# One decoder layer on one core: SyncE's place for a unit's transposed maxima within a slot

## The chip, the cores and the metric

The kernel runs on 1 core of one Trainium2 chip. The metric is device microseconds of one execution, as the median of several runs; lower is better.

## The reference, cut to what matters

64 sequences of 64 tokens with 128 features go through one decoder layer with a norm after each part: self-attention (16 heads of 8 features, no mask), cross-attention to a second input with rotary positions and a causal window, and a mixture of experts.

```python
x = layernorm(x + attn(x))                 # softmax(q k^T / sqrt(8)) v, 16 heads
x = layernorm(x + xattn(x, ctx, ctx))      # the same with rope, biases and a causal window of 64
x = layernorm(x + moe(x))                  # top 2 of 8 experts (silu), one gated shared expert
```

The softmax needs, for every query and head, the largest score, so that exp(score - max) stays in range. It is these maxima that the change is about.

## The kernel before, in words

**Tiles and units.** The 4096 tokens are cut into 8 groups of 512 (8 sequences), kept as 4 tiles of 128 tokens. A unit is one attention of one group: ("A", n) is the self-attention of group n, ("B", n) its cross-attention. The list of units (lines 54 to 62) is A0 A1 A2 B0 A3 B1 A4 B2 A5 B3 A6 B4 A7 B5 B6 B7, numbered 0 to 15.

**Slots.** The whole program is a loop over slots s from -2 to 18, written out in the same order on every engine. In slot s three units are at work: u = unit(s) is finished (scores in transposed order, exponentials, context, output projection), v = unit(s+1) has its scores made for the maxima alone, and w = unit(s+2) has q and k projected, split into a high and a low half in 16 bits, and sent on. The experts of group n follow in the two slots after its B unit. late(i) is true for units 2 and 15 only: there the projection of w comes at the end of the slot, and SyncE's order differs.

**How q and k reach the scores.** TensorE's projections leave q and k with one row per feature. To put many heads into one matmul they are stacked anew: SyncE spills the halves to a scratch in HBM (`spill`, lines 243 to 251: two DMAs of 256 and 128 KB) and reads them back into two shapes: rows (`stack_rows`, one DMA of 384 KB) and blocks (`stack_blocks`, for A four DMAs of 96 KB, for B two of 192 KB). The scores for the maxima (`half_scores` called by `scores`) take q in rows and k in blocks; `stack_for_scores` sends these two. The transposed scores (`t_scores`) take k in rows and q in blocks; `stack_for_t` sends these. So the stacks for the scores of w are read in slot s+1, and the stacks for its transposed scores in slot s+2. Each of these functions first waits for the spill to have landed and for the scores of the unit before of the same kind to be done with the tile.

**How the maxima travel.** In slot s VectorE reduces the scores of v to negated maxima (line 935), TensorE transposes them (`turn_maxima`, line 535) into the side bank, ScalarE copies that bank to neg_max_t (line 758, after line 778), and SyncE's `maxima` (lines 293 to 298) sends these 16 KB into one row of the q blocks by a DMA within SBUF (line 298). In slot s+1 TensorE's first transposed scores of that unit wait for this DMA (line 542).

**Order on TensorE at the start of a slot** (lines 668 to 687): the first projection of w, then for each tile t the transposed scores of u, the context of the tile before, and the scores of v; after tile 0 the second projection of w, where w is an A unit. TensorE works strictly in this order.

**Order on SyncE in a slot** (lines 300 to 332), the one list that the change touches:

```python
load_input(*after)                            # the input of unit s+3
if late(s + 2) and v: maxima(*v)
if w:
    spill(first); stack_for_scores(first)     # A: q then k; B: k then q
    spill(second); stack_for_scores(second)
    if not (v and v[0] == a):                 # not where v and w are of one kind
        stack_for_t(first); stack_for_t(second)
if v and not late(s + 2): maxima(*v)
```

After that come the load of xn (line 328) and the store of a finished group (line 332). All DMAs of the kernel are issued by SyncE onto one queue. GpSimd and ScalarE issue none.

Of the kernel before, what the change touches and what calls it, by code (L numbers as in the profile page):

```python
# [64 lines left out]
def unit(s):  # L65
    return UNITS[s] if 0 <= s < NU else None


def values_at(i):

    if not unit(i):
        return None
    same = i > 0 and UNITS[i - 1][0] == UNITS[i][0]
    return i - 1 if same else i - 2


def late(i):

    if not unit(i):
        return False  # L80
    earlier = [j for j in range(i) if UNITS[j][0] == UNITS[i][0]]
    return bool(earlier) and values_at(earlier[-1]) > i - 3
# [10 lines left out]
def normed_at(s):  # L93

    return experts_at(s - 1)[1]


def decoder_layer(nc, x, x_t, ctx_t, weights, router, row_consts, v_biases, biases, c_ident, c_masks,
                  c_den_ones, c_spread, out):
    ctx = ExitStack()  # L100
    with ctx:
# [133 lines left out]
        def _(sp):  # L235

            def load_input(a, n):
                if n > 0:
                    sp.wait_ge(in_split[a], n)
                sp.dma_start((xt if a == "A" else ct)[:], (x_t if a == "A" else ctx_t)[n])\  # L240
                  .then_inc(in_loaded[a], 16)

            def spill(a, n, part):
                count = 2 * n + (1 if (part == "q") == (a == "A") else 2)
                step, low = (1, 2) if part == "q" else (2, 1)
                slots = scratch[part + a].rearrange("s p t -> p s t")
                sp.wait_ge(hi_ready[a], count)
                sp.dma_start(slots[:, 0:step + 1:step], split[part + a][:, 0:1].to_broadcast([P, 2, G]))\
                  .then_inc(spilled[part + a], 16)
                sp.wait_ge(split_ready[a], count)  # L250
                sp.dma_start(slots[:, low], split[part + a][:, 1]).then_inc(spilled[part + a], 16)

            def stack_rows(a, part):

                rows, done = (q_rows, scores_stacked) if part == "q" else (k_rows, t_stacked)
                n_r, first = HEADS_IN[a], FIRST[a]
                src = scratch[part + a].rearrange("s (e g) t -> (s e) g t", g=H // n_r)
                sp.dma_start(rows[a][first:first + 3 * DH * n_r], src).then_inc(done[a], 16)

            def stack_blocks(a, part):  # L260

                blocks, done = (q_block, t_stacked) if part == "q" else (k_block, scores_stacked)
                n_r, first = HEADS_IN[a], FIRST[a]
                src = scratch[part + a].rearrange("s (d r g) t -> r (s d) g t", r=n_r, d=DH)
                for r in range(n_r):
                    sp.dma_start(blocks[a][first + r:first + 3 * DH * n_r:n_r, r], src[r]).then_inc(done[a], 16)  # L266

            def stack_for_scores(a, n, part):

                if n > 0:  # L270
                    sp.wait_ge(scores_written[a], 8 * n)
                sp.wait_ge(spilled[part + a], 32 * n + 32)
                if part == "q":
                    stack_rows(a, "q")
                else:
                    stack_blocks(a, "k")

            def stack_for_t(a, n, part):

                if n > 0:  # L280
                    sp.wait_ge(t_written[a], 8 * n)
                sp.wait_ge(spilled[part + a], 32 * n + 32)
                if part == "q":
                    stack_blocks(a, "q")
                else:
                    stack_rows(a, "k")

            def free_scratch(a, n):
                if n > 0:
                    sp.wait_ge(scores_stacked[a], STACK[a] * n)  # L290
                    sp.wait_ge(t_stacked[a], STACK[a] * n)

            def maxima(a, n):
                sp.wait_ge(max_t_ready[a], n + 1)
                if n > 0:
                    sp.wait_ge(t_written[a], 8 * n)
                row = q_block[a][MAX_ROW[a]:MAX_ROW[a] + 1].rearrange("p r g t -> p (r g) t")
                sp.dma_start(row, neg_max_t[a][:]).then_inc(max_stacked[a], 16)

            def slot(s):  # L300
                u, v, w, after = unit(s), unit(s + 1), unit(s + 2), unit(s + 3)
                if after:
                    load_input(*after)
                if u and v and u[0] == v[0]:
                    stack_for_t(*v, "q")
                    stack_for_t(*v, "k")
                if late(s + 2) and v:
                    maxima(*v)
                if w:
                    a, n = w  # L310
                    first, second = ("q", "k") if a == "A" else ("k", "q")
                    free_scratch(a, n)
                    spill(a, n, first)
                    if n == 0:
                        sp.wait_ge(zeroed[a], ZERO_FILLS[a])
                    stack_for_scores(a, n, first)
                    spill(a, n, second)
                    stack_for_scores(a, n, second)
                    if not (v and v[0] == a):
                        stack_for_t(a, n, first)  # L320
                        stack_for_t(a, n, second)
                if v and not late(s + 2):
                    maxima(*v)
                if v and v[0] == "A":
                    n = v[1]
                    if n > 0:
                        sp.wait_ge(res_ready["A"], n)
                    sp.dma_start(xn[:], x[n]).then_inc(xn_in, 16)
                done = normed_at(s)
                if done is not None:  # L330
                    sp.wait_ge(normed["C"], done + 1)
                    sp.dma_start(out[done], moe[:, done % 2]).then_inc(stored, 16)
# [7 lines left out]
            for dst, src in ((rows3, row_consts), (v_bias, v_biases), (den_ones, c_den_ones), (spread, c_spread)):  # L340
                sp.dma_start(dst[:], src).then_inc(loaded, 16)
            slot(-2)
            sp.dma_start(wo[:], weights[:, W_OA:NW]).then_inc(wo_in, 16)
            sp.dma_start(rw[:], router).then_inc(experts_in, 16)
            sp.dma_start(raw_1, weights[:, W_1:W_2]).then_inc(experts_in, 16)
            sp.dma_start(w2[:], weights[:, W_2:W_OA]).then_inc(experts_in, 16)
            for s in range(FIRST_SLOT + 1, LAST_SLOT + 1):
                slot(s)
# [893 lines left out]
```

## Time and profile before

| | |
|---|---|
| time before, median of 3 runs | 502.02 us (501.85 to 506.1) |
| the profiled execution's own time | 503.48 us |
| its span | 501.7 us |
| busy: TensorE matmul, VectorE, ScalarE, GpSimd | 388.8, 334.3, 224.6, 164.3 us |
| mean granted TensorE clock | 0.937 of full |
| share of the ending chain: TensorE, VectorE, "issue", DMA, GpSimd | 58, 15, 12, 6, 5% |

The span is the time between the first and the last instruction of that one execution. The chain is followed back from the last instruction to what released each step; "issue" is time in which an engine stood without a releaser that the profile can name. In a timeline row, the bracket at the end gives the idle time before the instruction.

### The profile page before, as it was taken

Reading aid. Unit: us, or ns where it says so; the run is one execution under the profiler, and the core shown is the slowest. Engines: PE = TensorE matmul, PEld = TensorE weight load, DVE = VectorE, ACT = ScalarE, POOL = GpSimd, SP = SyncE. Lnnn points to the kernel's source line nnn. Section 1 sums busy time; section 2 is a strip of 40 time slices with the busy share of each in tenths; the row PEclk is TensorE's granted clock in tenths of the full one; section 3 lists DMA queues with packets and bytes.
Section 4 is the critical chain, followed back from the end, with each engine's and each line's share of the span. In section 5 each row is a group of like instructions: output and inputs, shape, how many; then the busy total and the mean of one; then the engine's idle time right before and its main releaser. Section 6 shows DMA issues by size and latency. Waiting matters only on the chain.

```text
span 501.7 us, 18151 instructions
## 1 busy us (share of the span) xinstructions
PE 388.8 (78%) x7780; PEld 291.3 (58%) x7780; DVE 334.3 (67%) x938; ACT 224.6 (45%) x400; POOL 164.3 (33%) x163
## 2 busy tenths in 40 slices
PE   2353639609873999999979998899989848989692
PEld 0123425506652777676758676767667537777472
DVE  6794445405551786888677867686887546858974
ACT  2201424404441656555555556556546434653430
POOL 9600052230542053235322533252443242202213
PEclk9999868868995999999998999899999988999997
DMA  5484231583247406741655165326341242100001
GB/s 154 141 254 125 67 122 49 154 174 121 65 129 169 139 16 151 176 144 34 143 156 142 34 143 153 108 68 142 96 119 39 51 106 55 36 5 2 22 1 42
DMA packets 26592, 50.75 MB, mean 101 GB/s; under 512 B 3984, under 2 KB 17040, under 8 KB 24976
## 3 DMA queue, kind: packets, MB, share of 16 engines
q1 hardware_dynamic: 26512, 49.59, 37.7%
q8 instruction: 61, 1.00, 0.9%
q14 instruction: 19, 0.16, 0.1%
HBM read 34.63 MB, written 14.68 MB: 98 GB/s over the span
## 4 chain that ended last, share of the span: by engine, by line
PE 58%; DVE 15%; issue 12%; DMA 6%; POOL 5%; ACT 2%; SPq 2%; POOLq 0%; DVEq 0%; ACTq 0%
PE bank L515 12%; PE bank L619 9%; PE bank L558 6%; PE bank L451 5%; PE bank L567 5%; PE bank L587 5%; PE bank L453 4%; PE bank L452 4%; DVE moe L1047 3%; DVE stats L958 2%; SPq L266 2%; PE bank L506 2%; DMA scratch_qA<-split_qA 2%; DMA scratch_kA<-split_kA 1%; PE bank L577 1%
## 5 line engine op out<-in xcount | busy, mean ns | idle before, releaser
L769 ACT ACTIVATE probs<-bank 128x512 f32<-128x512 f32 x128 | 69.5, 596 | 90.1 <-PE bank L515 88.8
L1047 DVE SCALAR_TENSOR_TENSOR moe<-bank,gate,moe 128x128 f32<-128x128 f32 x256 | 71.8, 343 | 14.0 <-PE bank L619 13.2
L619 PEld LDWEIGHTS bank<-w,act_h 128*128 128x128 f32 x576 | 72.2, 191 | 12.0 <-ACT act_h L788 5.5
L619 PE MATMUL bank<-w,act_h 128*128 128x128 f32 x576 | 75.7, 279 | 3.4 <-ACT act_h L788 3.2
L788 ACT ACTIVATE act_h<-bank 128x512 f32<-128x512 f32 x72 | 41.6, 592 | 67.9 <-PE bank L453 67.4
L935 DVE TENSOR_REDUCE neg_maxB<-bank 128x8 f16<-128x512 f32 x64 | 41.3, 689 | 44.0 <-PE bank L515 44.0
L567 PE MATMUL bank<-probs,den_ones 128*32 128x64 f32 x2048 | 56.0, 226 | 3.1 <-issue 3.1
L935 DVE TENSOR_REDUCE neg_maxA<-bank 128x8 f16<-128x512 f32 x64 | 41.0, 687 | 24.6 <-PE bank L515 24.5
L515 PE MATMUL bank<-q_blockA,k_rowsA 128*64 128x256 f16 x256 | 22.8, 304 | 35.1 <-issue 25.5
L567 PEld LDWEIGHTS bank<-probs,den_ones 128*32 128x32 f32 x2048 | 41.2, 115 | 3.9 <-issue 3.7
L515 PEld LDWEIGHTS bank<-q_blockA,k_rowsA 128*64 128x64 f16 x256 | 13.6, 120 | 46.8 <-issue 44.6
L359 POOL TENSOR_TENSOR ct<-ct 128x512 f16<-128x512 f32 x8 | 9.3, 1158 | 82.1 <-ACT ct L726 82.1
L587 PE MATMUL bank<-wo,ctx_s 128*64 128x128 f32 x512 | 34.1, 290 | 2.1 <-DVE ctx_s L951 2.0
L587 PEld LDWEIGHTS bank<-wo,ctx_s 128*64 128x64 f32 x512 | 30.1, 146 | 5.1 <-DVE ctx_s L951 2.9
L781 ACT ACT_TABLE_LOAD x25 | 32.1, 1283 | 0.4
L451 PE MATMUL bank<-x2t,w 128*128 128x512 f16 x80 | 30.6, 382 | 0.0
L453 PE MATMUL bank<-x2t,w 128*128 128x512 f16 x80 | 30.3, 379 | 0.0
L452 PE MATMUL bank<-x2t,w 128*128 128x512 f16 x80 | 30.3, 379 | 0.0
L515 PE MATMUL bank<-k_blockB,q_rowsB 128*64 128x128 f16 x512 | 23.4, 238 | 8.8 <-DMA q_rowsB<-scratch_qB 5.9
L365 POOL TENSOR_TENSOR rope_sum<-roped 128x512 f32<-128x512 f32 x16 | 20.3, 1270 | 26.0 <-DVE roped L915 26.0
L558 PE MATMUL bank<-probs,v_blockA 128*32 128x64 f32 x1024 | 28.8, 233 | 0.0
L359 POOL TENSOR_TENSOR xt<-xt 128x512 f16<-128x512 f32 x7 | 8.1, 1157 | 62.5 <-ACT xt L726 62.4
(161 smaller groups left out, 804.7 us busy)
## 6 DMA issues: line engine op xcount, KB each, us to landing
q_rowsA<-scratch_qA SPq DMA_DIRECT2D x8, 384.0 KB
k_blockA<-scratch_kA SPq DMA_DIRECT2D x32, 96.0 KB
q_blockA<-scratch_qA SPq DMA_DIRECT2D x32, 96.0 KB
k_rowsA<-scratch_kA SPq DMA_DIRECT2D x8, 384.0 KB
k_blockB<-scratch_kB SPq DMA_DIRECT2D x16, 192.0 KB
q_rowsB<-scratch_qB SPq DMA_DIRECT2D x8, 384.0 KB
k_rowsB<-scratch_kB SPq DMA_DIRECT2D x8, 384.0 KB
q_blockB<-scratch_qB SPq DMA_DIRECT2D x16, 192.0 KB
```

The source lines that it names most:

```text
L451: pe.matmul(dst, weights16[:, 0, slot, :], moving16[:, 0, :], start=True, stop=False)
L452: pe.matmul(dst, weights16[:, 0, slot, :], moving16[:, 1, :], start=False, stop=False)
L453: return pe.matmul(dst, weights16[:, 1, slot, :], moving16[:, 0, :], start=False, stop=True)
L515: mm = pe.matmul(dst[64 * b:64 * b + 64, gg * width:gg * width + width], rows[a][:, g, lo:lo + 64], blocks[a][:, :, g, lo:lo + 64], start= ...
L558: mo = pe.matmul(ctx_bank[32 * c:32 * c + 32, at:at + S], v_block[a][:, PAIRS * t + p, 32 * x:32 * x + 32], probs[:, t % 2, p * P + x * S: ...
L567: md = pe.matmul(y_bank[32 * c:32 * c + 32, 0:S], den_ones[:, 4 * t + 2 * i + x, :], probs[:, t % 2, p * P + x * S:p * P + x * S + S], sta ...
L587: mm = pe.matmul(y_bank[64 * b:64 * b + 64, t * P:(t + 1) * P], ctx_s[:, t, i, :], wo[:, first + 2 * i + b, :], start=(i == 0), stop=(i == ...
L619: mm = pe.matmul(to[:, t * P:(t + 1) * P], source[:, t * P:(t + 1) * P], w2[:, e, :], start=True, stop=True)
L769: act.activation(probs[:, t % 2, half * 512:half * 512 + 512], place["t", a, n, t, half][:, :], ACT.Exp, scale=SCALE).then_inc(probs_ready ...
L788: act.activation(act_h[:, index % 4, :], place["h", n, e][:, :], ACT.Silu, scale=1 / W_SCALE).then_inc(silu_ready, 1)
L935: dve.tensor_reduce(neg_max[a][:, t, :].rearrange("p (r g) -> p g r", r=n_r)[:, n_g * half:n_g * half + n_g, :], place["scores", a, n, t, ...
L1047: ins = dve.scalar_tensor_tensor(out=moe[:, n % 2, t, :], in0=place["expert", n, e][:, t * P:(t + 1) * P], scalar=gate[:, n % 2, t, column ...
```

## The change

SyncE's call of `maxima` moves to an earlier place in the slot. Where w is a B unit, it stands between the spill of q and the stack of q for the scores. Where w is an A unit, it stands after both stacks for the scores and ahead of the stacks for the transposed scores. Where there is no w, it stays the last. In the slots where late(s+2) holds (0 and 13) it stays ahead of everything, and in slot -1, where v and w are both A, the order comes out the same. No instruction is added or taken away, and no other engine's program is touched.

```diff
                     stack_for_scores(a, n, first)
                     spill(a, n, second)
+                    if v and a == "B" and not late(s + 2):
+                        maxima(*v)
                     stack_for_scores(a, n, second)
+                    if v and a == "A" and not late(s + 2):
+                        maxima(*v)
                     if not (v and v[0] == a):
                         stack_for_t(a, n, first)
                         stack_for_t(a, n, second)
-                if v and not late(s + 2):
+                elif v:
                     maxima(*v)
```

## Rows read from the trace of the kernel before

**Rows 1.** Chain of waits at slot starts: start us, length us, what held it.

```profile
99.33 12.51 issue
...
149.74 8.96 issue
...
206.27 0.74 issue
...
253.15 1.71 issue
...
303.65 1.35 issue
```

**Rows 2.** Timeline of TensorE, starts of slots 2 and 4: start us, us, instruction.

```profile
111.84 1.06 PE L515 MATMUL bank<-q_blockA,k_rowsA 128*64 128x256 f16 x8 [12.51 <-issue]
112.67 1.09 PE L515 MATMUL bank<-k_blockB,q_rowsB 128*64 128x128 f16 x16
...
159.53 1.09 PE L515 MATMUL bank<-k_blockB,q_rowsB 128*64 128x128 f16 x16
```

**Rows 3.** Timeline of SyncE (SPq), odd slots 1, 3 and 5.

```profile
97.78 0.47 SPq L251 DMA_DIRECT2D scratch_qB<-split_qB  x1
101.43 0.33 SPq L258 DMA_DIRECT2D q_rowsB<-scratch_qB  x1
...
103.83 0.56 SPq L298 DMA_DIRECT2D q_blockA<-neg_max_tA  x1
...
144.30 1.01 SPq L251 DMA_DIRECT2D scratch_qB<-split_qB  x1
148.00 0.32 SPq L258 DMA_DIRECT2D q_rowsB<-scratch_qB  x1
...
196.45 0.32 SPq L258 DMA_DIRECT2D q_rowsB<-scratch_qB  x1
```

**Rows 4.** Tile neg_max_tA: its DMA in slot 1, then all 8.

```profile
DMA to landing us min/median/max: 7.9/7.9/7.9
...
DMA to landing us min/median/max: 2.2/7.4/8.1
```

**Rows 5.** Tile neg_max_tB: its 8 DMAs.

```profile
DMA to landing us min/median/max: 2.1/3.8/4.6
```

**Rows 6.** Timeline of ScalarE: maxima copied in slots 1, 3, 5; an input cast.

```profile
90.33 0.57 ACT L758 CAST neg_max_tA<-bank 16x512 f16<-16x512 f32 x1
...
143.59 0.57 ACT L758 CAST neg_max_tA<-bank 16x512 f16<-16x512 f32 x1
...
147.01 0.62 ACT L726 CAST xt<-xt 128x512 f16<-128x512 f32 x1
...
194.91 0.57 ACT L758 CAST neg_max_tA<-bank 16x512 f16<-16x512 f32 x1
```

**Rows 7.** Chain of waits in slot 14: a stack of q awaited.

```profile
409.28 4.39 DMA q_rowsB<-scratch_qB
```

**Rows 8.** Stretches after two idle gaps: us, busy by engine, PEclk, DMA share, GB/s.

```profile
111.84:117.69 5.85, 5.85 (x97) 4.10 (x99) 1.99 (x3) 2.77 (x5) 0.00 (x0) 0.50 0.51 165
...
158.70:162.06 3.36, 3.36 (x29) 2.06 (x31) 1.30 (x2) 1.10 (x3) 0.00 (x0) 0.50 0.33 83
```

**Rows 9.** Timeline of SyncE, slot 2, and its first issue of slot 3.

```profile
113.78 0.32 SPq L258 DMA_DIRECT2D q_rowsA<-scratch_qA  x1
...
118.42 3.00 SPq L266 DMA_DIRECT2D k_blockA<-scratch_kA  x4
121.70 3.06 SPq L266 DMA_DIRECT2D q_blockA<-scratch_qA  x4
...
125.86 0.56 SPq L298 DMA_DIRECT2D q_blockB<-neg_max_tB  x1
126.46 1.64 SPq L240 DMA_DIRECT2D xt<-in_x_t  x1
```

**Rows 10.** Timeline of TensorE, first scores of slot 3.

```profile
131.86 0.60 PE L515 MATMUL bank<-k_blockA,q_rowsA 128*64 128x256 f16 x8
```

## The prediction

> **What bounds the kernel now.** I read the page first (TensorE on the chain for 58% of the span, "issue" for 12%), then the chain of waits for its long pieces without a releaser, and then the timelines of TensorE and SyncE around those pieces. Five pieces of "issue" lie at the start of an even slot, right after the first projection of w: 12.51, 8.96, 0.74, 1.71 and 1.35 us [rows 1]. The instruction that ends the first is line 515 with q_blockA, the first transposed scores of slot 2 [rows 2]. Of what these scores need, the stacks were sent a slot earlier; what came last is the DMA of the maxima. SyncE issued it at 103.83 [rows 3] and it landed 7.9 us later [rows 4], at 111.73; TensorE began at 111.84 [rows 2]. So the idle time ends on this transfer, though the profile can't name it.
>
> The transfer is 16 KB. Over its 8 uses with A units it took between 2.2 and 8.1 us, median 7.4 [rows 4]; with B units 2.1 to 4.6 [rows 5]. The long ones stand behind four stacks of 1152 KB in all (q rows, k rows, two q blocks), which SyncE issues from 101.43 on [rows 3], and three of the four (768 KB) are wanted a whole slot later. The maxima themselves had been ready since 90.90, when ScalarE's copy ended [rows 6].
>
> **The change part by part.** It removes and adds nothing: SyncE issues the same DMAs. In slots 1, 3, 5, 7, 9 and 11 (w is B) the maxima pass four DMAs, in slot 12 one, in slots 2, 4, 6, 8 and 10 (w is A) five (four q blocks, k rows). It passes nothing on GpSimd's queue, which issues no DMA. Issue time on SyncE is the same sum.
>
> *Slot 1.* The maxima go out when the low half of q is spilled, at 97.78 + 0.47 = 98.25 [rows 3]; the copy is long done, so the moved wait costs nothing. Landing takes 2.1 to 4.6 us by [rows 5], so 100.4 to 102.9. TensorE, free since 99.33, does its transposed scores then, 1.06 us at most [rows 2], and is through by 104.0. Next in its order are the scores of B0, and they need the q rows. These go out at 101.43 as before, because SyncE waits there for the spill to land, not for its own time. A stack of the same size that was awaited alone took 4.39 us [rows 7]; upper bound 7.9 us, the landing of a transfer issued behind it [rows 4]. I take 4.39, since the q rows stand first of the four: 105.82. The scores of B0 began at 112.67 [rows 2]. Gain 6.8 us; by the upper bound 3.3.
>
> *Slot 3.* The same, all of it 6.8 us earlier. In the old clock: q rows at 148.00 [rows 3] + 4.39 = 152.39, against 159.53 [rows 2]: gain 7.1 us; by the upper bound 3.6. Here SyncE ends the spill at 144.30 + 1.01 = 145.31 [rows 3] and ScalarE's copy ends at 143.59 + 0.57 = 144.16 [rows 6], so again nothing waits. TensorE is free at 149.74 [rows 1], so the transposed scores are done before the q rows are there.
>
> *Slots 5, 7, 9.* TensorE is late itself (experts), the q rows land before it asks for them, and of the idle 0.74, 1.71 and 1.35 us [rows 1] some 0.2 us each would stay as the step from one matmul group to the next (my allowance; without it the sum is 0.6 larger). Gain 0.5 + 1.5 + 1.2 = 3.2 us. In slot 11 no such piece stands on the chain, in slot 12 the next slot's start waits for VectorE and the experts: nothing. The moved wait: in slot 5 the copy ends at 194.91 + 0.57 = 195.48 [rows 6], the issue takes 0.56, and the q rows go at 196.45 anyway [rows 3]. A margin of 0.4 us; if it goes, the q rows and all behind them come later by the excess, and they have over 5 us until 207.0.
>
> *Even slots.* Slot 3 began with TensorE's projections, not with the maxima, so there is nothing to win. Queued behind the waiting SyncE are now the A unit's q blocks and k rows, then the next input. In slot 2 the q blocks went out at 121.70 and the maxima at 125.86 [rows 9], just after their copy; in the old clock the q blocks would go at 126.42, 4.7 us later. Cover: they are read in slot 4, by an earlier TensorE at 149.74 - 6.8 = 142.9 at the soonest [rows 1], 16 us on. The input load behind them went out at 126.46 [rows 9], would go by 131.2 and is cast at 147.01 - 6.8 = 140.2 [rows 6], 9 us on. So nothing.
>
> But slot 2 now begins 6.8 us earlier while SyncE's backlog does not: q rows of A3 went out at 113.78 [rows 9] because the queue had to drain, and that stays. So k blocks may stay at 118.42, the last leaving by 121.42 [rows 9]. They are needed at 131.86 - 6.8 = 125.06 [rows 10]. With 2.1 to 4.4 us to land [rows 5, 7] they are there at 123.5 to 125.8: a loss of 0 to 0.8 us. The maxima of B0, now right behind them, have the same bounds. I take 0, and keep the loss for the range.
>
> *The sum.* 6.8 + 7.1 + 3.2 = 17.1 us. The profiled execution took 503.48 us, 1.78 outside its span of 501.7; it becomes 486.4. The median of the runs is 1.46 lower than that execution: 502.02 - 17.1 = 484.9 us.
>
> **The rivals.**
>
> *The clock comes up too.* After both long gaps the granted clock was 0.50, that is 1.2 GHz, for 5.85 us and 3.36 us of fully busy TensorE [rows 8]. The new gaps are broken by the transposed scores and end sooner. If the clock stayed at 2.4 GHz, at most half of each stretch is saved, 2.9 + 1.7 = 4.6 us: 480.3. Against it: two idle pieces of 2 to 3 us remain at each place, with little work between them. The Trainium skill, TensorE: Matmul & The Clock Gate (Part 1: The HAM clock gate), says the clock falls with idleness and comes back with sustained work, which speaks for this rival in its direction and leaves its size to the rows.
>
> *The backlog is the next wait.* If the k blocks of slot 2 take the longest landing seen behind other stacks, 7.9 us [rows 4], they are there at 129.3, and slot 3 starts its scores 4.3 us late: 489.2. For it: the k blocks go out right behind other traffic. Against it: by then nothing as large as the four stacks is ahead of them. In slot 4, where TensorE would be 13.9 us earlier in all, experts lengthen the slot, and the slack is larger.
>
> *The place in the queue does not matter.* Then the maxima are late for another reason, and nothing changes: 502.0. For it would be a queue that lets a small transfer overtake. The rows are against it: 7.9 us behind four stacks, 2.1 and 2.2 with little ahead [rows 4, 5]. The Trainium skill, DMA: Bandwidth & Descriptors (Queues, rings and completion order), says that each DMA engine takes descriptors in the order of the ring but that completion is not first in, first out per issuing engine. By its second half the small transfer might pass the stacks, and the move would be worth nothing; the trace agrees with the first half (landing 7.9 us).
>
> *Slower.* SyncE now stands in front of the A stacks until the copy of the maxima is done, 4.7 us in each of 5 even slots. If these stacks or the input behind them decide the slot that reads them, 5 x 4.7 = 23.6 us are lost against 17.1 won: 502.02 + 6.5 = 508.5. It decides once the delay exceeds the slack worked out above (16 us for the stacks and 9 for the input, each with the 4.7 us already taken, less what each takes to land). In slots 4 to 10 TensorE sets the length and loses none of it.
>
> **How the numbers follow.** Forecast 0.60 (484.9, its own range 483 to 488, which holds the small losses of slot 3 and half a microsecond per long gap for the q rows). Clock 0.15 (480 to 483). Backlog, with the q rows landing later than 4.39 us counted here too, 0.15 (488 to 492; both gaps at the upper bound would give 7.0 us back, 491.9). No effect 0.05, slower 0.03, and 0.02 for something between 492 and 497. The range 480.3 to 491 leaves out a little over a tenth. One per cent, 5 us, is about what a measurement of this kernel can tell from no change: faster 0.92, same 0.05, slower 0.03.
>
> **What would show it.** Right: the maxima of A units land 2 to 4 us after their issue; in slots 1 and 3 TensorE's idle time breaks into two pieces, the first ended by the maxima, the second, of 2 to 4 us, by the q rows of line 258; the pieces of slots 5, 7 and 9 are gone; q blocks of A leave SyncE right after the maxima of B. Wrong: one unbroken gap of 9 us or more at either place; a wait on the k blocks at the start of slot 3 or 5; the copy of the maxima holding up the q rows in slots 5 to 11. A landing of the maxima that stays at 7 us would end the theory.

## The result, and the profile after

The changed kernel takes 487.23 us (median of 4 runs) against 504.06 us of the kernel before (median of 4), a ratio of 0.965 with a 95% interval of 0.9578 to 0.9722: 3.5% faster, 16.8 us by the medians. The forecast was 484.9 us, 17.1 us under the 502.02 us known then, a ratio of 0.966; the measured time lies in its range of 480.3 to 491. Two later series of the same kernel, each beside the kernel before on its own chip, gave 0.9674 (0.9609 to 0.9739) and 0.9692 (0.9635 to 0.9749). Medians are of all runs of a series; ratios and intervals leave out the runs that fell into the chip's slower state.

The page of the profiled execution (487.04 us; the span, the busy time of each engine, and the ending chain by engine):

```profile
span 485.0 us, 18151 instructions
...
PE 390.1 (80%) x7780; PEld 291.6 (60%) x7780; DVE 334.0 (69%) x938; ACT 224.5 (46%) x400; POOL 164.3 (34%) x163
...
PE 57%; DVE 18%; DMA 8%; issue 7%; POOL 6%; SPq 2%; ACT 2%; POOLq 0%; DVEq 0%; ACTq 0%
```

The work is the same, and the span is 16.7 us shorter. "issue", the time with no releaser, fell from 12% to 7% of the chain, and the share of DMA, the waits for a transfer that the profile can name, rose from 6% to 8%. The timeline of SyncE, in slot 1 (first two rows) and slot 2 (last two), answers to [rows 3, 9]:

```profile
98.52 0.57 SPq L298 DMA_DIRECT2D q_blockA<-neg_max_tA  x1
...
101.60 0.33 SPq L258 DMA_DIRECT2D q_rowsB<-scratch_qB  x1
...
121.04 0.56 SPq L298 DMA_DIRECT2D q_blockB<-neg_max_tB  x1
121.70 3.23 SPq L266 DMA_DIRECT2D q_blockA<-scratch_qA  x4
```

The maxima leave 5.3 us earlier than in [rows 3], and the q rows leave within 0.2 us of when they did (101.43 before). All 8 landings of the A maxima, from the view of their tile, answer to [rows 4]:

```profile
DMA to landing us min/median/max: 2.1/2.7/4.2
```

The median went from 7.4 to 2.7 us. TensorE's timeline at the starts of slots 2 and 4 (its scores now stand in line 519) answers to [rows 2]:

```profile
101.84 0.63 PE L519 MATMUL bank<-q_blockA,k_rowsA 128*64 128x256 f16 x8 [2.13 <-issue]
...
106.25 1.06 PE L519 MATMUL bank<-k_blockB,q_rowsB 128*64 128x128 f16 x16 [3.78 <-DMA q_rowsB<-scratch_qB]
...
144.85 0.63 PE L519 MATMUL bank<-q_blockA,k_rowsA 128*64 128x256 f16 x8
...
147.34 0.64 PE L519 MATMUL bank<-k_blockB,q_rowsB 128*64 128x128 f16 x16 [1.86 <-DMA q_rowsB<-scratch_qB]
```

The gap of 12.51 us is now two of 2.13 and 3.78 us. The first ends with the maxima (issued at 98.52, landed 3.2 us later), the second with the q rows, by name. The gap of 8.96 us is now one of 1.86 us: the maxima were there before TensorE was free, so the two pieces that the forecast named for both places came at the first alone. The chain of waits shows the new limit, and two places that the forecast did not have, at 118.28 and 121.48 (start us, length us, what):

```profile
101.60 4.60 DMA q_rowsB<-scratch_qB
...
118.28 1.33 issue
...
121.48 3.56 PE bank L591 x32
...
142.78 4.51 DMA q_rowsB<-scratch_qB
```

Where the time went, from the two traces: the start of the scores of v in each slot, before minus after; the last row is by the span.

| stretch | won, us | running sum |
|---|---|---|
| slot 1 (scores of slot 2 at 112.67, then 106.25) | 6.4 | 6.4 |
| slot 2 | -1.4 | 5.0 |
| slot 3 (scores of slot 4 at 159.53, then 147.34) | 7.2 | 12.2 |
| slot 4 | -0.5 | 11.7 |
| slots 5 to 9 | 5.9 | 17.7 |
| from slot 10 to the end | -1.0 | 16.7 |

### The profile page after: what moved, and what is told of

It reads as the page before. It is cut to its first block, busy times and chain, and to the rows that moved or that the text cites. A ratio compares the mean times of both kernels' runs of the same rounds, so it can differ in the third digit from the quotient of the medians.

```text
span 485.0 us, 18151 instructions
## 1 busy us (share of the span) xinstructions
PE 390.1 (80%) x7780; PEld 291.6 (60%) x7780; DVE 334.0 (69%) x938; ACT 224.5 (46%) x400; POOL 164.3 (34%) x163
## 4 chain that ended last, share of the span: by engine, by line
PE 57%; DVE 18%; DMA 8%; issue 7%; POOL 6%; SPq 2%; ACT 2%; POOLq 0%; DVEq 0%; ACTq 0%
PE bank L519 11%; PE bank L623 10%; PE bank L562 6%; PE bank L591 6%; PE bank L455 5%; PE bank L571 5%; PE bank L457 4%; PE bank L456 4%; DMA q_rowsB<-scratch_qB 3%; DVE moe L1051 3%; DVE stats L962 2%; DMA scratch_qB<-split_qB 2%; PE bank L510 2%; SPq L266 1%; DVE neg_maxB L939 1%
## 5 line engine op out<-in xcount | busy, mean ns | idle before, releaser
L623 PEld LDWEIGHTS bank<-w,act_h 128*128 128x128 f32 x576 | 73.0, 193 | 12.2 <-ACT act_h L792 5.5
L591 PE MATMUL bank<-wo,ctx_s 128*64 128x128 f32 x512 | 35.8, 299 | 2.0 <-DVE ctx_s L955 2.0
L591 PEld LDWEIGHTS bank<-wo,ctx_s 128*64 128x64 f32 x512 | 31.6, 151 | 4.9 <-DVE ctx_s L955 2.6
L519 PE MATMUL bank<-k_blockB,q_rowsB 128*64 128x128 f16 x512 | 22.5, 233 | 12.6 <-DMA q_rowsB<-scratch_qB 11.4
L519 PE MATMUL bank<-q_blockA,k_rowsA 128*64 128x256 f16 x256 | 22.2, 298 | 11.7 <-DMA q_blockA<-neg_max_tA 9.5
L519 PE MATMUL bank<-k_blockA,q_rowsA 128*64 128x256 f16 x256 | 24.0, 305 | 6.1 <-DVE neg_maxA L939 2.9
```

Source lines behind the costliest of these rows:

```text
L519: mm = pe.matmul(dst[64 * b:64 * b + 64, gg * width:gg * width + width], rows[a][:, g, lo:lo + 64], blocks[a][:, :, g, lo:lo + 64], start= ...
L591: mm = pe.matmul(y_bank[64 * b:64 * b + 64, t * P:(t + 1) * P], ctx_s[:, t, i, :], wo[:, first + 2 * i + b, :], start=(i == 0), stop=(i == ...
L623: mm = pe.matmul(to[:, t * P:(t + 1) * P], source[:, t * P:(t + 1) * P], w2[:, e, :], start=True, stop=True)
```

## The experiments

The theory: the small transfer of the maxima waited behind the stacks in SyncE's queue, in the odd slots, and only that was won. I tested first which slots pay, then the place in the queue, then what limits next.

**Only the odd slots, only the even slots.** The first keeps the old place where w is an A unit, the second where w is a B unit.

```diff
 e1_b_only (against the changed kernel)
-                    if v and a == "A" and not late(s + 2):
-                        maxima(*v)
...
-                elif v:
+                if v and not late(s + 2) and not (w and w[0] == "B"):
                     maxima(*v)
 e2_a_only (against the changed kernel)
-                    if v and a == "B" and not late(s + 2):
-                        maxima(*v)
...
-                elif v:
+                if v and not late(s + 2) and not (w and w[0] == "A"):
                     maxima(*v)
```

> Only the odd slots (w is B) move their maxima; the even slots keep the old order. Queue theory: everything that the change won was won in the odd slots, so this gives the time of the change, 485 to 489 us, and in the trace the first scores of B0 come 6.4 us and those of B1 12 us earlier than before. Rival (the even slots' earlier maxima won part of it, the 3 us of slots 8 and 9 that no step of the prediction holds): 490 to 494.

> Only the even slots (w is A) move their maxima. Queue theory: no gain, 501 to 506 us, and both long gaps of TensorE at the starts of slots 2 and 4 stay whole (12.5 and 9 us). Rival (the even slots won part of it): 3 us or more faster than before.

The odd slots alone: 489.1 us against 501.88, ratio 0.9707 (0.9638 to 0.9776). The even slots alone: 501.93 us, ratio 0.9995 (0.996 to 1.0029). The chain of waits of the second has both long gaps (12.05 and 7.62 us), and one more piece, in slot 8, that matters below:

```profile
99.49 12.05 issue
...
148.89 7.62 issue
...
260.00 2.11 issue
```

So the even slots alone win nothing, as forecast, and the time of the odd slots alone can't be told from the whole: 489.1 is at the edge of the range given, and its interval overlaps that of the change.

Its trace shows a difference all the same. The first scores of B0 came 5.7 us earlier than before (106.98), those of B1 only 9.3 us (150.27), where 12 were expected. At the start of slot 3 TensorE now waits for the maxima of B0, which still stand behind the stacks of A: the chain, SyncE's timeline, and the view of the tile neg_max_tB in slot 2:

```profile
126.26 2.33 issue
...
124.73 0.55 SPq L298 DMA_DIRECT2D q_blockB<-neg_max_tB  x1
...
DMA to landing us min/median/max: 3.8/3.8/3.8
```

They landed at 124.73 + 3.8 = 128.53, and TensorE began at 128.59. In the change they left at 121.04 and landed 3.4 us later, and its transposed scores began at 126.35 without a wait. So the even slots do nothing alone, but once the odd slots have moved, slot 2's keeps off a new wait of 2.3 us.

**Slots 1 and 3 alone, and all but these two.**

```diff
 e8_slots_1_3 (against the kernel before)
...
+                    if s in (1, 3):
+                        maxima(*v)
                     stack_for_scores(a, n, second)
...
+                if v and not late(s + 2) and s not in (1, 3):
+                    maxima(*v)
 e12_all_but_1_3 (against the changed kernel)
-                    if v and a == "B" and not late(s + 2):
+                    if v and a == "B" and not late(s + 2) and s not in (1, 3):
                         maxima(*v)
...
-                elif v:
+                if v and (not w or s in (1, 3)):
                     maxima(*v)
```

> Only slots 1 and 3 move their maxima. Queue theory by its terms: 6.4 and 7.2 us are won there and 1.4 given back at the end of slot 2, so 490 to 492 us, and the short gaps of 0.7 to 1.7 us at the starts of slots 6, 8 and 10 stay. Rival (the short gaps would have gone anyway, once TensorE comes at another time): 487, the time of the change.

> The complement of the run that moved the maxima in slots 1 and 3 alone: here they move in all slots but these two. By the prediction's terms 3.2 us are won (499 us), and the long gaps at the starts of slots 2 and 4 stay whole. By the times of that run (it won 9.7 of some 17 us) 7 us are left for this one: 495 to 496.

Slots 1 and 3 alone: 494.33 us, ratio 0.9806 (0.9731 to 0.9881), by the ratio 9.7 us (6.0 to 13.5). That is less than the 12 expected, but the interval holds them; the rival's 487 lies outside it (488.4 at the edge). Its chain has the wait at the start of slot 3 too, with 2.63 us, which is the size of what is missing, and it keeps the short gaps at the starts of slots 6, 8 and 10, as expected:

```profile
127.84 2.63 issue
...
199.24 0.89 issue
...
246.71 1.54 issue
...
296.13 1.62 issue
```

All but these two: 496.97 us against 502.51, ratio 0.9908 (0.9875 to 0.994), by the ratio 4.6 us (3.0 to 6.3), between the two numbers given. Together 14.3 us, near the whole. The chain of the second run keeps the long gaps and has none at the starts of slots 6, 8 and 10 (the 1.27 us stand in the middle of slot 10):

```profile
100.21 12.17 issue
...
148.62 8.91 issue
...
309.64 1.27 issue
```

**The place in the queue.** Two kernels put the maxima behind one, and behind two, of the four stacks. The first was run twice.

```diff
 e3_behind_q_rows and e10_behind_q_again (against the changed kernel)
-                    if v and a == "B" and not late(s + 2):
-                        maxima(*v)
                     stack_for_scores(a, n, second)
-                    if v and a == "A" and not late(s + 2):
+                    if v and not late(s + 2):
                         maxima(*v)
 e6_behind_k_rows (against the kernel before; where w is an A unit as in the change)
...
                         stack_for_t(a, n, first)
+                        if v and a == "B" and not late(s + 2):
+                            maxima(*v)
                         stack_for_t(a, n, second)
+                    elif v and a == "B" and not late(s + 2):
+                        maxima(*v)
```

> In odd slots the maxima go behind the q rows (384 KB) and ahead of the other three stacks. Queue theory: they land right behind the q rows, some 0.3 us later, so in slots 2 and 4 the transposed scores start at the q rows' landing plus 0.3 and the scores 0.7 to 1 us later than in the change: 487.5 to 490 us in all. Rival (small transfers need not keep the order): the same as the change, with the transposed scores at 101.8.

> In odd slots the maxima go behind the q rows and the k rows (768 KB), ahead of the two q blocks. Queue theory: they land some 2.5 to 3.5 us after the q rows, so slots 2 and 4 lose 3 to 4 us each against the change: 493 to 496 us, halfway to before. Rival (only the last transfer of the four matters, or none): 487 or 503.

> The maxima behind the q rows once more, with more rounds. If the 5 us that this order cost the first time were a spread between runs: within 2 us of the changed kernel beside it. If the order itself costs more than the later transposed scores show (one unbroken gap of TensorE in place of two short ones): 4 to 6 us slower than the changed kernel.

Behind the q rows: 492.72 us, ratio 0.9792 (0.9732 to 0.9851), then 489.5 us, ratio 0.9782 (0.9733 to 0.9831). The first is over the range given; the second is 4.8 us above the change beside it, as the alternative of 4 to 6 us had it. Behind the k rows too: 494.15 us, ratio 0.9831 (0.9785 to 0.9877), in the range given. The timelines of SyncE and TensorE in the run again behind the q rows, slots 1 and 2 (its scores stand in line 517):

```profile
100.45 0.32 SPq L258 DMA_DIRECT2D q_rowsB<-scratch_qB  x1
100.88 0.57 SPq L298 DMA_DIRECT2D q_blockA<-neg_max_tA  x1
...
106.58 1.07 PE L517 MATMUL bank<-q_blockA,k_rowsA 128*64 128x256 f16 x8 [8.35 <-issue]
107.41 0.88 PE L517 MATMUL bank<-k_blockB,q_rowsB 128*64 128x128 f16 x12
```

And behind the k rows (line 521):

```profile
103.81 0.32 SPq L258 DMA_DIRECT2D q_rowsB<-scratch_qB  x1
...
104.71 0.56 SPq L298 DMA_DIRECT2D q_blockA<-neg_max_tA  x1
...
111.90 1.06 PE L521 MATMUL bank<-q_blockA,k_rowsA 128*64 128x256 f16 x8 [10.85 <-issue]
```

Counted from the issue of the q rows, the transposed scores start after 6.1 us with one stack (384 KB) ahead of the maxima, 8.1 us with two, and 10.4 us with all four (1152 KB) in [rows 2, 3]: 2.0 and 2.3 us for each further 384 KB. In the changed kernel it is 0.2 us. The last step is two DMAs of 192 KB and costs about what the one of 384 KB does. This is the theory's clearest sign: the wait is measured out by the bytes ahead in the queue, and nothing overtook.

The first order cost more than expected: by the ratios 5.9 and 4.5 us against the change beside it (the intervals just overlap in each series), where 0.7 to 1 us per gap was named. The traces show where it may lie. From the q rows' issue to the scores of v it takes 107.41 - 100.45 = 7.0 us here and 106.25 - 101.60 = 4.65 us in the change: 2.3 us. The transposed scores (0.8 us) come in front of them, and the maxima landed 5.6 us after their issue, at 106.48, where the 4.60 us of the change would have the q rows landed at 105.05, not 0.3 us before. At slot 4 it is 6.7 against 4.6. Together 4.4 us; the medians differ by 4.8 (489.5 against 484.74 of the change beside it). But the two executions with a trace differ by 1.2 us only (486.49, the fastest of its series, against 485.29), so that the 4.4 us are what the medians lose is not shown. Each of the two runs also has an unnamed stop in the middle of slot 4, of 3.06 and 1.42 us, of the kind that the last section tells of.

**The maxima from ScalarE's queue.** SyncE sends none; its order is otherwise that of before.

```diff
 e4_scalar_queue (against the kernel before; SyncE's maxima are taken out)
...
                 act.copy(neg_max_t[a][:], side_bank[0:H, :]).then_inc(max_t_ready[a], 1)
+                act.wait_ge(max_t_ready[a], n + 1)
+                if n > 0:
+                    act.wait_ge(t_written[a], 8 * n)
+                row = q_block[a][MAX_ROW[a]:MAX_ROW[a] + 1].rearrange("p r g t -> p (r g) t")
+                act.dma_start(row, neg_max_t[a][:]).then_inc(max_stacked[a], 16)
```

> SyncE's order is that of before without the maxima; ScalarE sends them from its own queue right after its copy, so they pass nothing and wait for nothing on SyncE. Queue theory: the place among SyncE's transfers is all that counts, so the time is that of the change within 2 us (485 to 489) and the maxima land 2 to 4 us after the copy. Rival (what counts is that SyncE was held back until the maxima were ready, which spread out its transfers): slower than the change by over 3 us. ScalarE's 16 issues of some 0.6 us may cost up to 3 us if they sit on the path.

487.86 us, ratio 0.9702 (0.963 to 0.9774): within 2 us of the change's 487.23, though not run beside it (ratios of the change: 0.965 to 0.9692). Slot 2's transposed scores (line 504) start as soon as TensorE is free, and the scores still wait for the q rows:

```profile
98.18 0.63 PE L504 MATMUL bank<-q_blockA,k_rowsA 128*64 128x256 f16 x8
...
105.93 1.06 PE L504 MATMUL bank<-k_blockB,q_rowsB 128*64 128x128 f16 x16 [7.13 <-DMA q_rowsB<-scratch_qB]
```

So it is not needed that SyncE be held back. It also shows that bringing the maxima 3.7 us earlier still wins nothing: the q rows end the wait.

**What limits next.** Two attempts to bring the q rows sooner, and the change beside each.

```diff
 e5_spills_first (against the changed kernel)
                     spill(a, n, first)
+                    if a == "B":
+                        spill(a, n, second)
+                        if v and not late(s + 2):
+                            maxima(*v)
...
                     stack_for_scores(a, n, first)
-                    spill(a, n, second)
-                    if v and a == "B" and not late(s + 2):
-                        maxima(*v)
+                    if a == "A":
+                        spill(a, n, second)
 e11_split_q_rows (against the changed kernel)
...
+                    sp.wait_ge(q_hi_spilled, 16 * n + 16)
+                    sp.dma_start(q_rows["B"][FIRST["B"]:FIRST["B"] + 2 * n_s], src[0:2 * n_s])\
+                      .then_inc(scores_stacked["B"], 16)
+                    sp.wait_ge(spilled["qB"], 16 * n + 16)
+                    sp.dma_start(q_rows["B"][FIRST["B"] + 2 * n_s:FIRST["B"] + 3 * n_s], src[2 * n_s:3 * n_s])\
+                      .then_inc(scores_stacked["B"], 16)
```

> The changed kernel once more, beside the three that follow on one chip: 485 to 489 us. A second profile shows which parts of the first one's slots 2 to 9 (a stop of 1.3 us inside a group of four matmuls at the end of slot 2, the 2.7 us won in slot 8) come again and which were chance.

> As the change, and in odd slots the spill of q goes out ahead of the k blocks too, with the maxima right behind it. If the q rows' chain (spill 3.6, stack 4.6 us) is what now ends the wait in slots 2 and 4: in slot 1 the q rows leave some 4 us earlier and, behind the k blocks, land 2 to 3 us earlier; in slot 3 the spill no longer stands behind the k blocks and lands 1 us earlier, but the q rows then share the queue with the k blocks and win 0 to 1. In all 483 to 485 us. Rival (the k blocks become the late ones): same as the change or slower by 1 to 2 us.

> The changed kernel, as the measure for the three beside it: 484 to 489 us.

> As the change, with the q rows of B in two DMAs: the high halves (256 KB) go when their spill has landed, the low half (128 KB) when its own has. If the stack of the q rows is what now ends the wait in slots 2 and 4, its last part lands some 3.3 us after the spill in place of 4.6: 1 to 1.5 us won in each of slots 1 and 3 and 0 to 1.5 at the start of slot 14, 2 to 4 us under the changed kernel. Rival (the landing is set by the traffic on the queue and not by this transfer's size): the same as the changed kernel, or 1 us slower for 8 more issues.

The change in the two series: 485.61 and 484.74 us. Its second profile again had the stop at the end of slot 2 (1.52 us at 118.75); neither it nor the first had the one that the kernel before shows in slot 8. Spills first: 488.78 us, ratio 0.9712 (0.9646 to 0.9778), against 0.9674 beside it: no gain, and the 483 to 485 was wrong. The q rows left 3.7 us earlier but behind the k blocks, and the chain shows what that cost, in slot 1 and in slot 14:

```profile
97.87 6.90 DMA q_rowsB<-scratch_qB
...
393.48 6.34 DMA q_rowsB<-scratch_qB
```

6.90 us in place of 4.60 ate 2.3 of the 3.7 us, and slot 14 lost 1.7 us that it had not to lose. Split q rows: 484.8 us, ratio 0.9714 (0.9661 to 0.9767), the same as the change; 2 to 4 us less was wrong. SyncE's timeline shows why:

```profile
102.85 0.33 SPq L278 DMA_DIRECT2D q_rowsB<-scratch_qB  x1
103.23 0.42 SPq L281 DMA_DIRECT2D q_rowsB<-scratch_qB  x1
```

The two halves of the spill land so close that the second DMA leaves 0.4 us after the first; it was then awaited for 4.87 us on the chain, where the change beside it awaited its one DMA for 4.84. The bytes were no nearer.

## Why the prediction was right, step by step

**What bounded the kernel.** Right. That the unnamed "issue" of 12.51 and 8.96 us was the wait for the maxima is shown by the runs that moved them alone: odd slots won, even slots alone did not, and the wait grew with the bytes ahead.

**Slots 1 and 3.** Forecast 6.8 and 7.1 us, traced 6.4 and 7.2. The term that carried the sum, 4.39 us for the q rows from [rows 7], was taken from a stack awaited alone; among the other stacks it measured 4.60 and 4.51 us on the chain, and 4.74 to 5.20 us in the two later profiles of the change.

**Slots 5, 7 and 9.** Forecast 3.2 us, traced 5.9 for slots 5 to 9. The starts of slots 6, 8 and 10 gave 0.8, 1.7 and 1.4 us of this, 3.9 in all: the short gaps went whole, and the 0.2 us that were to stay at each did not. This term was mis-sized by 0.7 us. The rest was not in the forecast: slot 8 gave 2.7 us more and slot 6 took 0.6. The chain of the kernel before has a stop of TensorE in the middle of 16 matmuls of slot 8, when no semaphore is waited for:

```profile
261.58 1.89 issue
```

Behind it the granted clock was at 0.50 for 3.4 us (264.46 to 267.87); in the changed kernel it was at full from 240 to 300. The stop stands at this place of the program in three traces: the kernel before, the even slots alone (2.11 us) and slots 1 and 3 alone (1.61 us). They are the three in which slot 7 keeps the old place, and none of the other eleven has it. So its going belongs to the new order; why is not shown. A second place later in slot 8 has shorter ones in some runs (1.51 us with the spills first, 0.96 and 0.69 behind the q rows). The stop in slot 10 stands before and after, with 2.10 and 1.95 us. The last section says what these stops go with.

**The sum** came nearer than its parts. The three terms measured 6.4 + 7.2 + 3.9 = 17.5 us, 0.4 over the forecast; what it did not have (2.7 us in slot 8, and -0.6, -1.4, -0.5 and -1.0 elsewhere) comes to -0.8 us. That these nearly cancel is luck.

**Slot 2 gave 1.4 us back,** where I had allowed 0 to 0.8, and for another reason. The k blocks left at 118.03 and the scores that read them began at 126.82; TensorE did not wait for them. It stopped for 1.33 us between the second and third of four like matmuls, and then did the 32 matmuls of the output projection in 3.56 us where the kernel before took 1.97. TensorE's timeline before:

```profile
124.95 0.28 PE L535 MATMUL bank<-ident,neg_maxB 128*16 128x128 f16 x2 [0.24 <-issue]
...
126.96 1.97 PE L587 MATMUL bank<-wo,ctx_s 128*64 128x128 f32 x32
```

This stop belongs to the change as well: it is 0.51 to 1.52 us long in the eleven traces in which slot 1 gave up the old place, and 0.14 to 0.24 us in the three that keep it. The stretches of the changed kernel (columns as in [rows 8]) show the clock there:

```profile
106.25:111.29 5.04, 5.04 (x91) 3.30 (x91) 1.99 (x3) 1.68 (x3) 0.00 (x0) 0.50 0.99 201
...
121.48:125.04 3.56, 3.56 (x34) 3.23 (x34) 0.00 (x0) 1.80 (x3) 1.15 (x1) 0.52 0.35 99
...
147.34:152.25 4.91, 4.91 (x107) 3.65 (x107) 2.17 (x4) 1.59 (x3) 1.23 (x2) 0.65 0.95 185
```

**The clock.** The rival came true in small part. After the gap at the start of slot 2 the clock was at 0.50, the low level, for 5.0 us where it had been 5.85; after that of slot 4 it was low for 3.4 of the 4.9 us (mean 0.65), as long as in the kernel before [rows 8]. Against that stands the new low stretch at the end of slot 2, behind 3.4 us in which TensorE was busy for 1.9; it cost the output projection 1.6 us. It varies between executions of the changed kernel: the second profile has the low stretches of slot 4 and of the end of slot 2, the third (485.29 us) neither of the two.

**Even slots and the slower rival.** The q blocks of A did leave 0.1 us behind the maxima, and SyncE waited for the copy of B's maxima 6 times, 11.4 us in all, against 3 times and 7.4 us before, not for 4.7 us more in each of five slots. No time was lost by it: the even slots alone changed nothing. But that there was nothing to win in the even slots was wrong. It held for the old start of slot 3; with the odd slots moved, TensorE comes earlier there and would wait 2.3 to 2.6 us for the maxima of B0.

**The place in the queue.** The rival that a small transfer may overtake is out for this queue. The Trainium skill, DMA: Bandwidth & Descriptors (Queues, rings and completion order), has both halves; of them the runs showed the order of the ring (2.0 to 2.3 us for each stack put ahead), and none showed the passing.

## What to carry to other kernels

When an engine's idle time has no named releaser, take the DMAs that its first instruction needs, add issue and landing, and see which one ends at the gap. A small transfer that is needed first should be issued ahead of the large ones of the same queue that are needed later; what it wins is only the way to the next transfer in the same order, so work that one out (here 4.5 us of stack) before counting the gap as won. A move that wins nothing alone can still be needed beside another: slot 2's paid only once slot 1's had brought TensorE forward.

## What was not expected of the hardware

Small in the sum, but not foreseen: TensorE stops in the middle of like matmuls, with no wait in the program. At the end of slot 2 it did so for 1.33, 1.52 and 0.97 us in the three profiles of the changed kernel (0.24 us before), in slot 8 for 1.89 us before. The page has a queue of its own for instructions:

```profile
q8 instruction: 61, 1.00, 0.9%
```

These are 61 packets of 16 KB; TensorE's program has 15812 instructions in the trace (weight loads and matmuls, 7780 of each, the rest almost all for semaphores), about 256 for each packet. The packed traces of the 14 runs hold 82 stops of 0.5 us or more without a releaser inside a group of like matmuls. Every one stands ahead of the 194th or 195th instruction of a block of 256, counted from the start, and ends 1.15 to 1.60 us after one of these packets has ended. (The other unnamed stops of this size, 29, stand at slot starts, ahead of transposed scores that need the maxima.) In slot 2 of the change the packet ended at 118.17 and the stop at 119.62; in slot 8 before, at 262.06 and 263.47. So by their place and time these are waits for TensorE's next instructions. No run moved the packets, so this is read from the traces and not shown by an experiment, and why a packet comes late stays open. Of the stops over 0.25 us there are 6.4 us in the kernel before and 7.4 us in the changed one: an order of transfers moves them about more than it removes them.

And 384 KB of k blocks put ahead of the q rows took from them what a stack takes from the maxima: 6.90 us against 4.60, 2.3 us more.
